# The last down products in two halves, and the fourth stage's statistics one slot later

### What is the reference?

```python
x = x + cross_attention(layernorm(x), ctx)          # stage 1
h = silu(layernorm(x) @ Wg) * (layernorm(x) @ Wu)   # stage 2, 4-bit weights, inner width 1376
x = x + h @ Wd
scores = einsum('bcn,bcm->bnm', ctx, layernorm(x)) / sqrt(64)   # stage 3, 512 x 512 for each of 16 batches
x = x + einsum('bnm,bcm->bcn', softmax(scores), ctx)
y = layernorm(x)                                    # stage 4
coeffs = softmax((y.mean(axis=1) @ Wq.T) @ keys.T / sqrt(128))
x = x + y @ W_org.T + sum_e coeffs[e] * ((y @ lora_down[e]) @ lora_up[e])
```

### What does the change do?

The last down products, in slot `FFN_END`, are made as before in two halves of two token tiles, but each half now signals its own semaphore. The additions of the first two tiles move from slot `FFN_END + 1` to `FFN_END`. In slot `FFN_END + 1` the third addition comes first and the statistics of pair `HP` (4) behind it; the third stage's normalisation of that pair moves to the next slot, behind its row maximum.

The fourth stage's statistics of a pair, and the power on GpSimd, move from the end of the slot that sums the pair into the slot after it: on VectorE behind that slot's row maximum and low part, on GpSimd behind that slot's product with the reciprocal of the row sum. The normalisation stays in that slot, further down. The last pair, summed in the last slot, stays where it was. Two semaphores are merged into others (`s_blank` into `s_const`, `s_bn3` into `s_st3`).

```diff
@@ pe_piece
             elif k == FFN_END:
-                mm = down(pe, 2 * FT - 1, (2 * h, 2 * h + 1))
-                if h == 1:
-                    mm.then_inc(s_d, 1)
+                down(pe, 2 * FT - 1, (2 * h, 2 * h + 1)).then_inc((s_dh, s_d)[h], 1)
@@
+        def token_stats(dve, p):
+            dve.wait_ge(s_ve, 4 * (p + 1))
+            ln_stats(dve, X4, p)
+
@@ dve_slot
                 dve.tensor_reduce(nm1[:, t % 4:t % 4 + 1], s_bank(t)[:, :], AX, ALU.max, negate=True).then_inc(s_m1, 1)
+            if k == FFN_END + 2:
+                dve_queries(dve, HP)
             if k in WEIGHTS_AT:
...
+            if k - 1 in SUMMED and SUMMED[k - 1] % 2 == 1:
+                token_stats(dve, SUMMED[k - 1] // 2)
             if k - 1 >= WIDE:
                 dve_extra(dve, k - 1)
...
+            if k == FFN_END:
+                dve.wait_ge(s_dh, 1)
+                add_down_one(dve, HP)
+                add_down_one(dve, HP + 1)
             if k == FFN_END + 1:
-                add_down_one(dve, HP)
+                dve.wait_ge(s_d, 2 * FT)
+                add_down_one(dve, HP + 2)
                 dve_stats(dve, HP)
-                add_down_one(dve, HP + 1)
-                add_down_one(dve, HP + 2)
-                dve_queries(dve, HP)
             if k == FFN_END + 2:
                 add_down_one(dve, HP + 3)
-            if k in SUMMED and SUMMED[k] % 2 == 1:
-                p = SUMMED[k] // 2
-                dve.wait_ge(s_ve, 4 * (p + 1))
-                ln_stats(dve, X4, p)
+            if k == SLOTS - 1:
+                token_stats(dve, PAIRS - 1)
             if k - 1 in SUMMED and SUMMED[k - 1] % 2 == 1:
                 x4_apply(dve, SUMMED[k - 1] // 2)
@@ add_down_one
-            dve.wait_ge(s_d, 2 * FT)
             dve.tensor_tensor(acc[:, p, :], f_d[p % HP][:, :], acc[:, p, :], ALU.add).then_inc(s_y2, 1)
@@ pool_slot
+            if k - 1 in SUMMED and SUMMED[k - 1] % 2 == 1:
+                ln_power(pool, X4, SUMMED[k - 1] // 2)
             for n in RANK_DONE.get(k, ()):
                 rank_lo(pool, n)
...
-            if k in SUMMED and SUMMED[k] % 2 == 1:
-                ln_power(pool, X4, SUMMED[k] // 2)
+            if k == SLOTS - 1:
+                ln_power(pool, X4, PAIRS - 1)
```

More of the change, by code:

```diff
@@ L416, in pe_first @@
         def pe_first(pe):
-            pe.wait_ge(s_const, 4)
+            pe.wait_ge(s_const, 7)
             pe_tokens(pe, 0)
@@ L858, in ln_apply @@
                               ALU.subtract, ALU.mult).then_inc(s_xn, 1)
-        s_blank = sem("s_blank")
         s_param, s_zi = sem("s_param"), sem("s_zi")
@@ L871, in block_kernel @@
         s_tx2, s_x2hi, s_x2lo = sem("s_tx2"), sem("s_x2hi"), sem("s_x2lo")
+        s_dh = sem("s_dh")
         s_g, s_u, s_d, s_gact, s_hval, s_hhi, s_hlo, s_y2 = (
@@ L945, in sp_tables @@
         def sp_tables(sp, kinds):
-            sp.wait_ge(s_blank, 2)
+            sp.wait_ge(s_const, 6)
             for k in kinds:
@@ L1265, in dve_between @@
             if j == TABLES + 2 and where == "end":
-                dve.wait_ge(s_blank, 3)
+                dve.wait_ge(s_const, 6)
                 dve.tensor_scalar(shift[:, :], pid[:, :], 7, 2, ALU.bitwise_and, ALU.logical_shift_left).then_inc(s_idx_n, 1)
@@ L1386, in block_kernel @@
         s_cx, s_kq = sems("s_cx", 2), sems("s_kq", 2)
-        (s_bn3, s_st3, s_rs3, s_xn3, s_cR, s_cRl, s_qR, s_qRl, s_th) = (
-            sem(f"s_{n}") for n in ("bn3", "st3", "rs3", "xn3", "cR", "cRl", "qR", "qRl", "th"))
+        (s_st3, s_rs3, s_xn3, s_cR, s_cRl, s_qR, s_qRl, s_th) = (
+            sem(f"s_{n}") for n in ("st3", "rs3", "xn3", "cR", "cRl", "qR", "qRl", "th"))
         s_ct_out, s_ct_in = sem("s_ct_out"), sems("s_ct_in", 2)
@@ L1534, in dve_stats @@
             dve.wait_ge(s_y2, q + 1)
[L1535 to L1538, removed]
+            dve.bn_stats(st3[:, :], acc[:, q, :]).then_inc(s_st3, 1)
+            dve.wait_ge(s_st3, 3 * q + 1)
+            dve.bn_aggr(mv3[:, q % 2, :], st3[:, :]).then_inc(s_st3, 1)
+            dve.wait_ge(s_st3, 3 * q + 2)
             dve.tensor_scalar(mv3[:, q % 2, 1:2], mv3[:, q % 2, 1:2], LN_EPS, None, ALU.add).then_inc(s_st3, 1)
         def pool_norm(pool, q):
-            pool.wait_ge(s_st3, q + 1)
+            pool.wait_ge(s_st3, 3 * (q + 1))
             pool.tensor_tensor(rs3[:, q % 2, 0:1], mv3[:, q % 2, 1:2], half_neg[:, 0:1], ALU.pow).then_inc(s_rs3, 1)
@@ L2199, in _ @@
             pool.memset(inv_sqrt_t[:, :], float(T) ** -0.5).then_inc(s_const, 1)
[L2200 to L2203, removed]
+            pool.memset(z_raw[:, :, :], 0).then_inc(s_const, 1)
+            pool.memset(idx_raw[:, :], 0).then_inc(s_const, 1)
+            pool.iota(pid[:, :], pattern=[[0, 1]], base=0, channel_multiplier=1).then_inc(s_const, 1)
+            pool.wait_ge(s_const, 6)
             pool.affine_select(out=ident[:, :], in_=ident[:, :], compare_op=ALU.not_equal, fill=1.0, base=0,
```

### Where does the old version spend its time?

The page is one execution under the profiler, slowest core; times in us unless marked ns, Lnnn a source line. Parts: engine busy times, 40 slices in busy tenths (PEclk is TensorE's granted clock), DMA queues, the critical chain, the costliest instruction groups (busy, mean ns, idle before and its releaser), DMA issues. The chain is left out here.

```text
span 1059.7 us, 18632 instructions
## 1 busy us (share of the span) xinstructions
PE 1028.2 (97%) x5968; PEld 888.6 (84%) x5968; DVE 705.6 (67%) x1428; ACT 531.9 (50%) x1964; POOL 475.8 (45%) x450
## 2 busy tenths in 40 slices
PE   6899999999999999999999999999999999898998
PEld 5798998989999899998999989778777877677876
DVE  6776766766667667676676776754344667889862
ACT  3665555555555555555555545533223445556521
POOL 4544646455555554645645434300013437576521
PEclk9999999999999999999999999999999999899999
DMA  8445766667787776767765554275022156333401
GB/s 290 137 127 153 230 202 194 191 202 208 202 229 224 208 204 199 215 199 231 229 209 179 177 155 153 94 228 132 1 70 64 44 144 156 91 90 90 110 11 40
DMA packets 182133, 167.19 MB, mean 158 GB/s; under 512 B 48336, under 2 KB 133856, under 8 KB 182036
## 3 DMA queue, kind: packets, MB, share of 16 engines
q1 hardware_dynamic: 176676, 148.31, 49.0%
q0 software_dynamic: 4496, 16.91, 5.4%
q10 hardware_dynamic: 864, 0.79, 0.2%
HBM read 103.70 MB, written 49.80 MB: 145 GB/s over the span
## 5 line engine op out<-in xcount | busy, mean ns | idle before, releaser
L829 POOL TENSOR_TENSOR rms<-msq,half_neg 128x4 f32<-128x4 f32 x64 | 80.1, 1252 | 263.5 <-DVE msq L729 263.5
L456 PEld LDWEIGHTS bank<-wqkv,kvT 128*128 128x128 f32 x1536 | 192.4, 191 | 5.0 <-issue 0.4
L436 PE MATMUL bank<-wqkv,kvT 128*128 128x512 f32 x768 | 194.1, 401 | 1.6 <-DVE bank L737 1.2
L456 PE MATMUL bank<-wqkv,kvT 128*128 128x256 f32 x1536 | 194.6, 283 | 0.2 <-issue 0.2
L502 PE MATMUL bank<-wo,aoT 128*128 128x512 f32 x768 | 190.6, 397 | 0.3 <-DVE aoT L671 0.3
L436 PEld LDWEIGHTS bank<-wqkv,kvT 128*128 128x128 f32 x768 | 140.2, 189 | 30.8 <-issue 1.4
L502 PEld LDWEIGHTS bank<-wo,aoT 128*128 128x128 f32 x768 | 139.6, 188 | 26.7 <-DVE aoT L671 0.7
L618 ACT ACTIVATE prob<-bank,nmax 128x128 f32<-128x128 f32 x256 | 90.4, 365 | 50.4 <-DVE nmax L691 50.4
L658 ACT ACTIVATE aoT<-bank 128x512 fp32r<-128x512 f32 x64 | 38.2, 597 | 118.0 <-PE bank L523 118.0
L832 POOL TENSOR_TENSOR pT<-pR,pT 128x512 fp32r<-128x512 f32 x64 | 82.2, 1285 | 14.5 <-ACT pT L607 14.5
L625 ACT ACTIVATE qB<-bank 128x128 f32<-128x128 f32 x256 | 67.3, 278 | 40.0 <-PE bank L436 33.7
(11 more groups left out here) (165 smaller groups left out, 1998.9 us busy)
## 6 DMA issues: line engine op xcount, KB each, us to landing
q_turn<-qB SPq DMA_DIRECT2D x64, 256.0 KB, 2.7
qT<-q_turn SPq DMA_DIRECT2D x64, 256.0 KB, 4.2
p_turn<-pB SPq DMA_DIRECT2D x64, 256.0 KB, 2.1
pR<-p_turn SPq DMA_DIRECT2D x64, 256.0 KB, 3.1
qS<-qhl SPq DMA_DIRECT2D x32, 256.0 KB, 3.8
wo_raw<-in_L_xattn_Wo_dram SPq DMA_DIRECT2D x30, 256.0 KB, 3.1
wqkv_raw<-in_L_xattn_Wq_dram SPq DMA_DIRECT2D x29, 256.0 KB, 2.9
wload<-w_gu SPq DMA_DIRECT2D x20, 256.0 KB, 3.4
```

Source lines behind the costliest of these rows:

```text
L436: mm = pe.matmul(b_q[:, :], kvT[:, l, kt, p, 1:3, :], wqkv[:, par, r, kt, 0:QW], start=(kt == 0 and n == 0), stop=(kt == KT - 1 and n == 2))
L456: mm = pe.matmul(kv_bank(st, 0)[:, b * 256:(b + 1) * 256], kvT[:, l, kt, p, 2 * b:2 * b + 2, :], wqkv[:, par, r, kt, QW:QKV], start=(kt == ...
L829: pool.tensor_tensor(rms[:, 0:4], msq[:, 0:4], half_neg[:, 0:4], ALU.pow).then_inc(s_rq, 1)
```

### How fast was the old version?

| | |
|---|---|
| median of 3 runs (lowest to highest) | 1058.88 us (1058.35 to 1060.15) |
| the profiled execution, its span | 1061.51 us, 1059.7 us |
| TensorE matmul busy | 1028.2 us, 97% |
| TensorE weight load busy | 888.6 us, 84% |
| VectorE busy | 705.6 us, 67% |
| ScalarE busy | 531.9 us, 50% |
| GpSimd busy | 475.8 us, 45% |

### What happened to the run time?

New time over old: 1.0049, so close to no change.

| | before | changed |
|---|---|---|
| median, lowest to highest (6 runs each) | 1060.20 us, 1058.35 to 1062.12 | 1065.25 us, 1064.29 to 1066.93 |
| ratio, 95% interval | | 1.0049, 1.0038 to 1.0060 |
| the profiled execution's span | 1059.7 us | 1063.8 us |

The change made the kernel 5 us slower. The prediction was 1056.1 us, with a range up to 1059.3.

A forecast was written before the change was run, and what follows sets the result against it. The prediction took TensorE, busy 97% of the span, to bound the kernel. Its terms, 1.0 + 1.0 + 0.5 + 0.3 = 2.8 us off 1058.9, gave 1056.1 us, range 1052.3 to 1059.3.

The forecast's parts named there:

- TensorE bounds the kernel.: Whole span: TensorE is busy 97%, so only its idle time and its slow stretch can shrink.
- 0.5 us in all: Six other fourth-stage pairs: some waits shrink a little, 0.5 us off after about 0.7 us of exposed GpSimd power.
- The rival of the prediction: 940 to 1000 us: VectorE limits, exposed power idles it 3.5 us over five pairs; 1060.4 us; chance of slower 0.11.
- 2.0 us of gains: Gains that the rival's 3.5 us of idle time eats; the prediction calls them only "the 2.0 us".
- About 1.0 us: Fourth stage's first statistics shown: behind maximum and low part, they cut the scores matmuls' 1.91 us wait by about 1.0 us.
- 1.0 us off: End of feed-forward: two additions one slot earlier bring the third about 2 us sooner; values matmuls' 1.02 us wait shrinks.
- The granted clock, 0.3 us: 910 to 920 us: the slow stretch may vanish with the wait before it; under a tenth counted, 0.3 us.
- The price of the slow clock: 910 to 920 us, granted clock 0.66: the slow stretch costs some 3.4 us.

### Why was the prediction wrong?

**The main cause.** The change puts a pair's statistics on VectorE, the power -1/2 on GpSimd and the normalisation on VectorE into one slot, next to each other. VectorE has nothing to do in between, and stands idle for mostly 0.74 us while GpSimd computes 128 numbers in 0.55 us. Before, the statistics were one slot ahead and the round trip was hidden behind a row maximum and a low part. The changed kernel has seven such waits more, 4.8 us of idle time. The two of pairs 0 and 6 cost nothing in the profiled execution; the five of pairs 1 to 5, 3.6 us, fall where the kernel came later by 0.6 to 1.4 us at each. With the normalisation of pairs 2 to 6 moved one slot on, so that the round trip is hidden again and all else stays, the kernel took 1061.12 us instead of 1065.25, where the kernel before took 1060.2: 4.1 of the 5.0 us lost are gone. With the statistics and powers alone put back it took 1060.43 us (ratio 1.0003, 0.9994 to 1.0012), and with all but them put back 1064.56 us (1.0044, 1.0031 to 1.0058); the ratios are to the kernel before.

**"TensorE bounds the kernel."** True of the whole span, 97% busy, and misleading for the stretch from 920 to 1000 us, where pairs 2 to 5 come. The 20 us window from 960 had VectorE at 18.81 us busy and TensorE at 18.13: VectorE was the engine with the least slack, and the waits on it were paid nearly in full. At pair 3, normalised in slot 40 at about 950 us, the same eleven VectorE instructions take 4.94 us instead of 4.11; the difference of 0.83 us is the 0.74 us wait and about 0.09 us in which the small last statistics instruction used to overlap with independent work.

**"0.5 us in all" off for the other six pairs, "after the price".** This is the main step that failed. The price is the power on GpSimd, no longer hidden. It was named rightly, about 0.7 us a pair, and was then set off against a gain that no row carried: an earlier row maximum in the slot behind a sum is worth nothing if the next slot's comes later by more. The row maxima around pair 3 show it: slot 40's came about 1 us sooner against the course of before, slot 41's 0.83 us later, and the lag stayed until the next pair. Instead of 0.5 us off, pairs 3, 4 and 5 cost 0.8, 0.8 and 0.6 us in the trace. The rival of the prediction, VectorE as the limit and 0.7 us lost for each of five pairs, 3.5 us, was the right account of these pairs. Its time, 1060.4 us, was still too low, since it kept 2.0 us of gains that did not come. With pairs 0 and 1 put back and pairs 2 to 6 moved, the kernel took 1064.09 us, 3.9 us over the kernel before.

**"About 1.0 us" off in the fourth stage's first statistics shown (pair 2, slots 30 to 33).** The wait of the scores matmuls that was read did shrink, by 1.07 us: the scores matmuls waited 0.84 us for the exponential, and not 1.91. But a new one of 1.41 us came right behind, of the transposes for the late normalisation, and from slot 30's row maximum to slot 32's the kernel lost 1.22 us. The normalisation was slower here as well, 1.41 us where it had been 0.93: it now starts 0.14 us after GpSimd, done with the power, has begun a subtraction of 1.27 us on 128x512 elements. The gain of one wait was counted without asking which wait would end last then.

**"1.0 us off" at the last down products.** The 1.02 us wait of the values product for the third addition went, and the two early additions did fit into idle time. Yet with this part of the change alone the kernel is as fast as before, 1060.43 us. The third stage's normalisation of pair 4, moved behind the row maximum of slot 26, stands ahead of that slot's low part; it waits 0.21 us for GpSimd and takes 1.24 us, and TensorE's transposes wait 1.44 us for the low part, where they waited 0.5 us. So the wait mainly changed its owner. That this is all that ate the gain is read from the trace and was not tried by itself; in the one profiled execution of that kernel about 0.6 us were gained between the row maxima of slots 23 and 63, and its median shows none of it.

**The granted clock, 0.3 us.** The stretch at the lower clock did not vanish. In the profiled execution it came earlier and was shorter: 0.83 over 900 to 910 us, where it had been 0.66 over 910 to 920, so about 1.7 us lost instead of 3.4. That is one execution of each. The mean granted clock of all of them shows no difference, 0.9973 for the changed kernel (six executions, 0.996 to 0.998) and 0.9972 for the kernel before (24, 0.995 to 1.000), so the median gained nothing by it. The price of the slow clock was put somewhat high too: executions of the kernel before with a clock of 0.995 took 1061.6 us on average (4), those with 0.998 took 1059.6 (11). By these, an estimate, 3.2 us of missing clock (0.003 of the span) cost 2.0 us of time.

What stays open: with pairs 0 and 1 put back the kernel took 1064.09 us instead of 1065.25, so they seem to cost about 1.2 us. The intervals of the two ratios overlap, so this rests on the trace. There it is all at pair 1, where slot 24's row maximum came 1.4 us later against the one of slot 23. The round trip is not all of it: the wait is 0.66 us. VectorE also sits idle for 1.11 us ahead of slot 23's row maximum in the changed kernel, at a place where the statistics stood before and it had no idle time. No run separates the two.

### What carries over to other kernels?

A statistics chain that crosses to another engine and back (variance, power, normalisation) needs independent work between its two ends where the engine that waits for it has no slack; moving only its first part later, with the last where it was, uncovers the round trip, here 0.44 to 0.74 us each time. Ask of each stretch which engine has no slack, not which has the largest share of the span: on that engine, reordering can only pay by removing idle time, and an instruction that is helped by going first delays the one that it overtakes. The same wait was free at pair 0, where TensorE was busy nearly all the time. When a wait is about to go, look for the one that comes next at the same place before its length is counted as gain.

### What did the runs show of the hardware that was not expected?

The same normalisation (128x512, one input and two numbers a partition, on VectorE) took between 0.55 and 1.51 us in the changed kernel, by what GpSimd did beside it: 0.55 us at 952.42 with GpSimd idle, 1.41 us at 925.48 with a GpSimd subtraction of 1.27 us started 0.14 us earlier, and 1.51 us at 896.88 with one of 1.29 us started 0.07 us earlier. The Trainium skill, "SBUF — State Buffer", section "SBUF: two separate sides", states that VectorE operations in a two-port mode and GpSimd operations take a shared pair of ports as an exclusive lock, and that the later one blocks for the whole instruction. The trace fits: the first subtraction ended at 926.61, and the normalisation 0.28 us later at 926.89; the second ended at 898.10, and the normalisation 0.29 us later at 898.39. No row shows the mode in which the normalisation runs, so that part rests on the page. So where this VectorE instruction starts just behind a large one of GpSimd, the meeting costs more than the wait that is seen, here 0.86 us on top of 0.73.

The way to GpSimd and back takes nearly the same time in most cases: five of the seven new waits for the power are 0.73 or 0.74 us long, for 0.55 us of work on 128 numbers; the other two are 0.44 and 0.66 us.
